# First-stage loads and norms reordered, and the head stage's work banks exchanged, in a transformer layer on 8 cores

### Which function is being tuned?

```python
# x: (4, 2048, 2048) f32; all weights f32
def _layernorm(x, axis=-1, eps=1e-5):
    m = jnp.mean(x, axis=axis, keepdims=True)
    v = jnp.var(x, axis=axis, keepdims=True)
    return (x - m) / jnp.sqrt(v + eps)

def attn(x, wq, wk, wv, wo):                 # 16 heads of 128
    q, k, v = (split_heads(x @ w.T) for w in (wq, wk, wv))
    scores = jnp.einsum('bhqd,bhkd->bhqk', q, k) / sqrt(128)
    attn = jax.nn.softmax(where(causal, scores, neg_inf), axis=-1)
    return merge_heads(jnp.einsum('bhqk,bhkd->bhqd', attn, v)) @ wo.T

def ffn(x, w_gate, w_up, w_down):            # hidden 8192
    return (silu(x @ w_gate.T) * (x @ w_up.T)) @ w_down.T

x = x + attn(_layernorm(x), wq, wk, wv, wo)
x = x + ffn(_layernorm(x), w_gate, w_up, w_down)
```

### What was edited?

In the first stage x tiles 0 to 3 are loaded first, all on SyncE's queue; GpSimd's first weight load waits until x tile 2 has landed. X tile 4 waits for weight load 1, x tile 5 for weight load 2. The statistics of tile n+1 are taken ahead of the norm of tile n for n = 0 to 2, then norm 3 comes ahead of statistics 4, and norm 4 ahead of statistics 5. TensorE's order and ScalarE's copies are changed to suit: transposes 0, 1, 2, the first half product of tile 0, transpose 3, then the first half products of tiles 1 to 3; four tiles are now done in halves, not three. In the head stage count `n` takes bank 7 when even and 6 when odd, in place of the other way round, and the first query chunk no longer waits for the last reads of the value stage (`v_vp` 56); the second does.

```diff
@@ pe_program
     pe.wait_ge(k.d_eye, 16)
     for n in range(3):
         turn(n)
-        v_pair(n, 0)
+    v_pair(0, 0)
+    turn(3)
+    for t in range(1, 4):
+        v_pair(t, 0)
     v_pair(0, 1)
     v_pair(1, 1)
-    turn(3)
+    turn(4)
     v_pair(2, 1)
-    for n in range(4, NKT):
+    v_pair(3, 1)
+    for n in range(5, NKT):
         turn(n)
         v_tile(n - 1, 0)
@@ work_bank (and the four copies that read these banks)
-        return 6 + n % 2
+        return 7 - n % 2
@@ pe_program
     pe.wait_ge(k.a_t, 64)
+    q_chunk(0, 0)
     pe.wait_ge(k.v_vp, 56)
-    q_chunk(0, 0)
     q_chunk(0, 1)
@@ dve_program
     def stats(n):
-        if n in (1, 2):
-            dve.wait_ge(k.d_xs[n - 1], 16)
-        else:
-            dve.wait_ge(k.d_x[n % 5], 16 * (n // 5 + (0 if n % 5 in (1, 2) else 1)))
+        dve.wait_ge(k.d_x[n % 5], 16 * (n // 5 + 1))
...
+    stats(0)
     for n in range(3):
-        stats(n)
+        stats(n + 1)
         norm(n)
-    stats(3)
-    for n in range(3, NKT):
+    norm(3)
+    stats(4)
+    norm(4)
+    stats(5)
+    for n in range(5, NKT):
         if n + 1 < NKT:
             stats(n + 1)
         norm(n)
@@ act_program
+    deviation(0)
     for n in range(3):
-        deviation(n)
+        deviation(n + 1)
         turn_copies(n)
-    deviation(3)
-    for n in range(3, NKT):
+    turn_copies(3)
+    deviation(4)
+    turn_copies(4)
+    deviation(5)
+    for t in range(4):
+        v_tile_copy(t)
+    for n in range(5, NKT):
         if n + 1 < NKT:
             deviation(n + 1)
         turn_copies(n)
-        if n == 3:
-            v_tile_copy(0)
-        v_tile_copy(n - 2)
+        if n > 5:
+            v_tile_copy(n - 2)
@@ sp_program
-    for n in [0] + list(range(3, NKT)):
-        if n == 3:
-            sp.wait_ge(k.d_wva[2], 16)
+    for n in range(NKT):
+        if n in (4, 5):
+            sp.wait_ge(k.d_wva[n - 3], 16)
         if n >= 5:
             sp.wait_ge(k.v_norm, n - 4)
@@ pool_program
+    pool.wait_ge(k.d_x[2], 16)
     wva_load(0)
-    for n in (1, 2):
-        pool.dma_start(out=sb["xt%d" % n][:, :], in_=k.xkv[n * 128:(n + 1) * 128, :]).then_inc(k.d_xs[n - 1], 16)
     wva_load(1)
```

More of the change, by code:

```diff
@@ L354, in build_nc @@
         k.d_x = sems("d_x", 5)
-        k.d_xs = sems("d_xs", 2)
         k.d_wva = sems("d_wva", 8)
@@ L958, in k_copy @@
         dve.tensor_copy(sb["k%d" % (h % 2)][:, c * 512:(c + 1) * 512],
-                        bank(k, 6 + n % 2)).then_inc(k.c_w[n % 2], 1)
+                        bank(k, 7 - n % 2)).then_inc(k.c_w[n % 2], 1)
     def row_max(h, i):
@@ L985, in add_a @@
             dve.wait_ge(k.d_xr[pos % 3], 16 * (pos // 3 + 1))
-        dve.tensor_add(sb["x2a"][:, pos, half * 512:(half + 1) * 512], bank(k, 6 + n % 2),
+        dve.tensor_add(sb["x2a"][:, pos, half * 512:(half + 1) * 512], bank(k, 7 - n % 2),
                        sb["xr%d" % (pos % 3)][:, half * 512:(half + 1) * 512]).then_inc(k.c_w[n % 2], 1)
@@ L1275, in q_copy @@
         act.wait_ge(k.p_w[n % 2], n // 2 + 1)
-        act.mul(sb["q%d" % (h % 2)][:, c * 512:(c + 1) * 512], bank(k, 6 + n % 2), -ISQ).then_inc(k.c_w[n % 2], 1)
+        act.mul(sb["q%d" % (h % 2)][:, c * 512:(c + 1) * 512], bank(k, 7 - n % 2), -ISQ).then_inc(k.c_w[n % 2], 1)
     def o_copy(h, half):
@@ L1280, in o_copy @@
         act.wait_ge(k.p_w[n % 2], n // 2 + 1)
-        act.copy(o_at(k, h, half), bank(k, 6 + n % 2)).then_inc(k.c_w[n % 2], 1)
+        act.copy(o_at(k, h, half), bank(k, 7 - n % 2)).then_inc(k.c_w[n % 2], 1)
     def exp(h, i):
```

### What does the profiler show before the change?

How to read it: one execution, slowest core, us unless ns; L and a number is a source line. 1 busy time by engine, 2 the same in 40 slices (tenths; PEclk the granted TensorE clock), 3 DMA queues, 4 the chain that set the end, 5 groups by cost and what they waited for, 6 DMA issues and landing times.

```text
span 2019.9 us, 27537 instructions; the slowest of 8 cores (2001.8 to 2019.9 us)
## 1 busy us (share of the span) xinstructions
PE 1967.4 (97%) x9696; PEld 934.3 (46%) x9696; DVE 1242.3 (62%) x1620; ACT 438.3 (22%) x721; POOL 253.2 (13%) x478
## 2 busy tenths in 40 slices
PE   5999999999998999999999999999899999999999
PEld 3544445555554554444444444444344444444444
DVE  5636657777776755765656656655445555547564
ACT  3600024444443420111111111100111211110100
POOL 0100000000000011111111111111111111211110
PEclk9999999999999999999999999999899999999999
DMA  9920049899999979688888556888666655659873
GB/s 251 216 47 1 11 74 124 130 134 130 124 147 113 136 147 183 116 128 131 134 134 154 84 88 130 173 180 171 155 91 88 90 87 84 86 87 212 172 153 84
DMA packets 320341, 251.47 MB, mean 124 GB/s; under 512 B 244432, under 2 KB 248656, under 8 KB 317264
## 3 DMA queue, kind: packets, MB, share of 16 engines
q0 software_dynamic: 71840, 144.73, 46.4%
q1 hardware_dynamic: 248368, 104.99, 25.8%
HBM read 313.62 MB, written 28.31 MB: 169 GB/s over the span
## 4 chain that ended last, share of the span: by engine, by line
PE 91%; DMA 5%; DVE 1%; SPq 1%; issue 1%; POOL 0%; ACT 0%; DVEq 0%; POOLq 0%; ACTq 0%
PE psA L744 32%; PE psB L744 16%; PE psW L599 10%; PE psW L744 8%; PE psW L589 5%; PE psA L512 5%; PE psA L533 3%; PE psW L633 3%; PE psA L618 2%; DMA pt<-p 2%; PE psB L533 1%; PE psW L709 1%; PE psA L709 1%; SPq L1372 1%; DMA wva<-wva_t 1%; DMA r<-x2t 1%
## 5 line engine op out<-in xcount | busy, mean ns | idle before, releaser
L1155 DVE TENSOR_TENSOR psB<-m,psA 128x1024 f32<-128x1024 f32 x94 | 115.5, 1229 | 306.5 <-PE psA L744 306.5
L744 PE MATMUL psA<-h,s 128*128 128x512 bf16 x992 | 226.8, 382 | 9.3 <-DVE r L1176 9.3
L599 PE MATMUL psW<-h,wk 128*128 128x512 bf16 x1024 | 230.2, 379 | 0.0
L744 PE MATMUL psB<-t,a 128*128 128x512 bf16 x816 | 186.4, 379 | 0.0
L744 PE MATMUL psA<-h,a 128*128 128x512 bf16 x752 | 170.0, 379 | 0.0
L744 PEld LDWEIGHTS psA<-h,s 128*128 128x128 bf16 x992 | 97.6, 98 | 128.6 <-issue 13.3
L1289 ACT ACTIVATE p<-psA,stats 128x1280 bf16<-128x1280 f32 (+1 forms) x64 | 105.4, 1647 | 230.9 <-DVE stats L970 230.9
L599 PEld LDWEIGHTS psW<-h,wk 128*128 128x128 bf16 x1024 | 100.2, 98 | 117.7 <-issue 0.2
L1145 DVE TENSOR_TENSOR psW<-m,psA 128x512 f32<-128x512 f32 x94 | 65.4, 696 | 140.8 <-PE psA L744 138.7
L1345 ACT COPY m<-psW 128x512 f32<-128x512 f32 x94 | 55.1, 587 | 417.6 <-DVE r L1184 164.8
L744 PE MATMUL psW<-t,s 128*128 128x512 bf16 x560 | 133.6, 379 | 1.1 <-DVE psW L1145 1.1
(11 more groups left out here) (190 smaller groups left out, 2602.5 us busy)
## 6 DMA issues: line engine op xcount, KB each, us to landing
a<-wg_t POOLq DMA_DIRECT2D x124, 256.0 KB, 6.6
a<-wd_t POOLq DMA_DIRECT2D x96, 256.0 KB, 7.6
a<-wu_t POOLq DMA_DIRECT2D x64, 256.0 KB, 6.6
r<-x2t SPq DMA_DIRECT2D x16, 1024.0 KB, 10.4
xt<-xkv SPq DMA_DIRECT2D x14, 1024.0 KB, 6.5
wk<-wk_t POOLq DMA_DIRECT2D x16, 512.0 KB, 7.3
xr<-xkv POOLq DMA_DIRECT2D x16, 512.0 KB, 6.3
x2t<-piece SPq DMA_DIRECT2D x128, 64.0 KB, 5.9
```

The lines of the kernel that those rows point to most:

```text
L599: mm = pe.matmul(bank(k, b), sb["wk"][:, cc, :], h1[:, cc, c * 512:(c + 1) * 512], start=(cc == 0), stop=(cc == NKT - 1))
L744: mm = pe.matmul(bank(k, b), left[:, c, :], right(c), start=(c == 0 and not more), stop=(c == 7), skip_group_check=more)
L1155: dve.tensor_tensor(k.psB[:, :], twice, cross, AOP.add).then_inc(k.v_post, 1)
```

### How fast was the old version?

| what | before |
|---|---|
| time, median of 3 runs | 2024.59 us (2023.37 to 2026.02) |
| span of the profiled execution (slowest core, 3) | 2019.9 us |
| spans of the 8 cores | 2001.8 to 2019.9 us |
| granted TensorE clock, mean by core | 0.994 to 0.997 |
| PE (TensorE matmul) busy | 1967.4 us (97%) |
| DVE (VectorE) busy | 1242.3 us (62%) |
| ACT (ScalarE) busy | 438.3 us (22%) |
| POOL (GpSimd) busy | 253.2 us (13%) |
| chain that ended last | PE 91%, DMA 5%, DVE 1% |

### What did the forecast say?

TensorE was taken to bound the kernel from 49 us on, loads and VectorE's statistics and norms before. About 3.2 us at transpose 5 and 1.7 us at the head stage, together 4.9 off 2024.6, gave 2019.8 us (2016.8 to 2023.2).

### Did it help?

Run time stayed within half a per cent, up by 0.41%.

| what | before | after |
|---|---|---|
| time, median of 22 runs each | 2024.82 us | 2033.45 us |
| ratio after to before, 95% interval | | 1.0041 (1.0026 to 1.0056) |
| span of the profiled execution | 2019.9 us (core 3) | 2030.1 us (core 7) |
| start of transpose 5, median of the 8 cores (range) | 49.6 us (48.3 to 51.8) | 56.0 us (50.9 to 57.3) |
| start of the first key chunk, median of the 8 cores (range) | 261.6 us (260.3 to 263.8) | 266.3 us (261.3 to 267.4) |

The kernel became slower. The ratio is 8.3 us of 2024.8, with 5.3 to 11.3 us in its interval.

What follows compares the result with a forecast made beforehand.

Steps and rivals of the forecast that it cites:

- The bank exchange covers a hole of 1.7 us: Head stage start: query chunk 0, 3.45 us long, in bank 7 covers TensorE's wait for bank 6 whole; 1.7 us off.
- TensorE has the same work left behind transpose 5, so that the start of this transpose decides: First stage: TensorE runs without a hole from transpose 5 at 49.34 us, so only its earlier start gains, about 3.2 us.
- X tile 4 lands at 32 to 34 us: First-stage loads: x tile 4 shares the engines with the last two weight loads; before, its statistics started at 36.23 us.
- TensorE, whose half products wait for the last weight load, is ready at about 45.5 us: First stage, ahead of transpose 5: TensorE ready at about 45.5 us, norm 5 ended at 44 to 47 us.
- the other side: First stage: late last weight load starts half products and transpose 5 5 us later, about 2028 us; slower: chance 0.03.
- The rate of 140 GB/s for weights: First-stage loads: weights, cast on the way, load at about 140 GB/s, 3.7 us each; x at about 330 GB/s.
- The gain hoped for: First stage: an earlier norm 5 and TensorE ready at about 45.5 us take off about 3.2 us, once.

### Why was the prediction wrong?

It forecast 2019.8 us, 4.9 us less; the kernel took 8.3 us more.

- **The bank exchange covers a hole of 1.7 us: right.** With that part alone the hole ahead of the first query chunk is gone (last product at 253.75 us for 1.73 us, query chunk at 255.47 us), and the time was the same within its uncertainty (ratio 0.9996, 0.9982 to 1.0010).
- **TensorE has the same work left behind transpose 5, so that the start of this transpose decides: right.** It moved from 49.6 to 56.0 us, median of the cores, 6.4 us; less the 1.7 us, that is the 4.6 us seen at the first key chunk (261.6 to 266.3 us, to the rounding).
- **X tile 4 lands at 32 to 34 us: missed on six of the eight cores.** It landed at 34.2 us on the slowest core, with tiles 5 and 6 there when VectorE came to them, so that norm 5 could have been done there at about 46 us. Over the eight cores it was there at 33.4 to 39.7 us, median 36.8 us, which is no earlier than in the kernel before (36.2 us). Its issue waits for the second weight load; that had landed by 24 to 25 us, as forecast, on four cores, and only by 28 to 30 us on the other four.
- **The failed step is "TensorE, whose half products wait for the last weight load, is ready at about 45.5 us".** That needed the load by about 38 us, since 24 half products (2.8 us), transpose 4 (0.9 us) and 32 half products (3.7 us) come behind it. It landed at 45.7 us on the slowest core (42.1 to 47.5 us over the cores). TensorE waited 10.6 us for it, did the 24 products behind it in 5.28 us at a granted clock of 0.50, and was ready at 55.65 us. Norm 5 (the normed x tile 5, which transpose 5 takes) waited with it, as ScalarE's copies of transpose 4 stand ahead of its deviation, and ended at 55.64 us.

The main cause of the measured outcome is that this last weight load lost the transfer engines to x tiles 4 to 8, issued from 24.35 to 30.24 us beside it. The prediction counted transfers one after another by megabytes and let only x tile 4 go beside the weights; the buffers of tiles 5 to 8 were free, so SyncE sent them at once when the third weight load was there. Until then (18 to 28.16 us) the weights' queue moved 1.67 MB; in the 17.5 us from there to the landing it moved 0.38 MB, with 20.6% of the engines, beside 4.82 MB of x with 84.5%. From 30 to 42 us the two queues moved equally many packets (447 and 453), and a packet of the weights is 0.5 KB, one of x 7.3 KB. What shows the cause: with x tile 5 and all behind it held until that load had landed, and nothing else changed, TensorE's wait fell to 0 to 2.2 us and the load landed at 37.2 us, median of the cores, in place of 47.0 us. With no, one, two and five x tiles beside it, it landed at 33.6, 37.2, 40.2 and 47.0 us. In the time the same shows less sharply: a ratio of 1.0019 (1.0003 to 1.0034) with tile 5 held, against 1.0041 (1.0026 to 1.0056) for the whole change and 1.0037 (1.0022 to 1.0052) for its first stage's part alone; the intervals overlap. With the bank exchange alone the ratio was 0.9996.

The sum had the other side in it: weight loads starting after x tile 2, transpose 5 later by 5 us, about 2028 us. That was the way it went, with 6.4 us where it said 5, but it was given a chance of only 0.03 for slower. The rate of 140 GB/s for weights was about right for the stretches in which they have the engines to themselves (1.67 MB in 10.2 us after the change), and it was used for one in which they do not (0.38 MB in 17.5 us). The trace of before shows next to nothing of that case: when SyncE's x tiles joined the weights there, from 26.3 us on, only 42 packets of the weights were left on the slowest core, though these took up to 2.2 us.

The gain hoped for was not there either. With x tile 4, 5 or 6 and all later ones held until the last weight load had landed, the median core's transpose 5 came at 50.6 to 51.9 us, against 49.6 us before. On the slowest core of either profile the transfer engines were busy throughout the first 45 us, before and after (DMA share 1.03 and 1.02), so a better order for VectorE seems to be paid for in weights, and the other way round; this is argued, not shown.

What is left of the loss: the time rose by 8.3 us (5.3 to 11.3) and 4.6 us of it are at the first key chunk. The time is that of the slowest core, and part of the rest lies there. The spans of all eight cores, averaged over the executions counted, were 2011.0 us in the kernel before, 2008.8 us with the bank exchange alone, 2017.5 us with the first stage's part alone and 2011.8 us with tile 5 held: 2.2 less, 6.5 more and 0.8 more, close to what their first key chunks show (2.5 earlier, 6.7 and 1.0 later). The times of the slowest core went by 1.4 less, 8.0 more and 3.7 more in the same averages. For the whole change, in executions measured apart from these, the average was 2016.9 us. Why the slowest core loses more than the average one stays open; TensorE's waits for transposed probabilities, up to 12.3 us by core after and up to 7.5 us before, are too scattered in one profile each to put it down to them.

### What carries over to other kernels?

When loads on two queues are in flight together, do not add them up in order of need: ask which issue is released by which wait, and how many transfers of the other queue will stand beside the last load of the one that TensorE waits for. Compare their packets too: here a load in packets of 0.5 KB fell to 0.23 MB in 12 us beside one in packets of 7.3 KB, which moved 3.32 MB. Holding loads back is a choice of who waits: after moving a load forward, look for the one that it pushed back, and whether an in-order engine (here ScalarE, with transpose copies ahead of the next deviation) spreads that wait to work that had its data. A wait of 10.6 us cost TensorE 2.5 us more as it resumed at half its clock (24 products in 5.28 us, 2.78 us at the full clock in the kernel with tile 5 held), and a wait of 3.6 us did the same on core 0 with tile 6 held (5.28 us). And look at all cores before a landing time is taken as given: the second weight load was there at 24 us on one core and at 30 us on another.

### What did the runs show of the hardware that was not expected?

The two cores of each pair (0 and 1, 2 and 3, 4 and 5, 6 and 7) do not get their first loads alike, and in three of the four pairs which one is ahead changed between these runs. The changed kernel with x tile 4, 5 or 6 and all later ones held until the last weight load has landed; SyncE's issue that waits for that load, by core, us:

```
x tile held   core 0   1     2     3     4     5     6     7
tile 4        31.3  35.9  35.6  32.3  31.9  34.8  31.6  35.5
tile 5        39.0  36.0  36.2  38.9  35.1  38.7  38.3  35.4
tile 6        39.3  41.1  41.2  38.8  39.0  41.3  37.9  41.1
```

In every pair one core is 1.8 to 4.6 us behind the other, and the late one's first key chunk comes 3 to 9 us later. Since the metric is the slowest core, a stage bound by loads is paid at the late core's time. The kernel before has it too: its transpose 5 starts at 48.5 and 51.8 us on cores 0 and 1. The Trainium skill, "HBM Reference", section "Specifications (TRN2)", says that the two cores of a pair share one memory domain's bandwidth. An uneven split of it at the start would give such rows; whether it is that, and why, was not tested.
